# Five group loops written out in full, or kept as a loop over turns of three groups

## The chip, the cores and the metric

The kernel runs on one core of a Trainium2 chip. The metric is the device time of one execution in microseconds (us). The kernel before takes 13859.05 us, the median of three runs (13852.17 to 13884.47).

## The reference

Four graph layers over 12500 nodes with 128 features and 212500 edges (sorted by destination), each applied to `relu(layernorm(x))` and added to `x`. Cut to what the loops around the change compute:

```
gat_conv, twice:  e = leaky_relu(alpha_src[src] + alpha_dst[dst]);  softmax over the edges of one dst
                  out = segment_sum(alpha[:, None] * h[src], dst)
transformer:      alpha = einsum(q[dst], k[src]) / 4;  softmax over the edges of one dst, 8 heads
                  agg = segment_sum(a[:, :, None] * v[src], dst)
max:              msgs = z[dst] @ Wd + z[src] @ Ws + edge_weight * ww + bm;  segment_max(msgs, dst)
mean:             segment_sum(h[src], dst) / max(count, 1)
```

So there are five passes over all edges: GAT, GAT, transformer, max, mean. Between them are six short stages over the nodes (matrix products and norms).

## The kernel before, in words

An edge pass cuts the 212500 edges into 1664 chunks of 128 edges. Sixteen chunks are a group (`G`), so there are `NG` = 104 groups; four chunks are a quad, and a group has four quads. Since edges are sorted by destination, the 128 edges of a chunk touch at most a window of 128 neighbouring nodes, whose sums stand as 128 columns of the tile `acc`, which stays on chip.

What each engine does for one chunk or quad:

- GpSimd (POOL) gathers: one indirect DMA per chunk brings the 128 source rows from device memory into `rows[slot]`. There are `SLOTS` = 3 buffers of a group each, so POOL can run three groups ahead; from the fourth group on it waits, quad by quad, for the semaphore that says that TensorE has used the old rows (`summed`, in the max pass `messages`). In four of the five passes this is `pool_gathers_in_line` (L1185), a Python loop of its own that writes out all 104 groups; in the transformer pass it is `pool_gathers` (L1171).
- TensorE (PE) multiplies the gathered rows by a one-hot matrix of the chunk (`hot`), which gives the chunk's contribution to its window in PSUM.
- VectorE (DVE) adds each window to `acc` at a column that it reads from the table `base` into a register (`load_bases`, L1198: a TENSOR_LOAD on the engine's sequencer), and computes the softmax's scores, running maxima and scales. An address made from such a register costs a small instruction of the sequencer (shown as FUSED_REGOPS in the profile and as ISA in the program's order).
- ScalarE (ACT) makes `hot` (GAT, transformer), or copies transposed maxima (max pass). It does nothing in the mean pass.
- SyncE (SP) issues the small loads of each group, and in the transformer pass the 16 windows of `q_rows` per group.

Engines are tied together by semaphores that only count up: group `g` waits for a value such as `g * QUADS + (j + 1)`. Each engine's program for a pass is a body over groups, handed to `groups_loop` (L145). There is no scheduler: the order is as written. `groups_loop` is called for SP, DVE, ACT and PE in the passes (L1248, L1337, L1369, L1398; L1468, L1570, L1628, L1696; `steps` in the max pass, L2098 to L2108, and L2124; L2401, L2448, L2464) and for POOL in `pool_gathers` (L1183). Bodies take `g` as a Python number or as a loop register: `uses` (L186), `wait` (L124) and `Chain` (L160) work with both.

Of the kernel before, what the change touches and what calls it, by code (L numbers as in the profile page):

```python
# [25 lines left out]
SLOTS = 3  # L26
# [16 lines left out]
def chunk_counts(E):  # L43

    groups = -(-E // GE)
    return groups * G, groups
# [24 lines left out]
def build(nc, t, out):  # L71
# [8 lines left out]
    NCH, NG = chunk_counts(E)  # L80
# [63 lines left out]

    def groups_loop(eng, body):  # L145

        for g in range(NG):
            body(g, g % SLOTS)

    def turns_loop(eng, turns, body):  # L150
# [1020 lines left out]
    def pool_gathers(pool, begun, idx_in, used, per_group, table, idx, rows, parts=1):  # L1171


        def body(g, slot):
            pool.wait_ge(idx_in[slot], (uses(g, slot) + 1) * 16)
            for k in range(G):
                if k % (G // parts) == 0:

                    wait_apart(pool, used, (g - SLOTS) * per_group + per_group * (k * parts // G + 1) // parts, (begun, 1))
                pool.indirect_dma_start(out=rows[slot][:, k, :], out_offset=None, in_=table[:, :],  # L1180
                                        in_offset=bass.IndirectOffsetOnAxis(ap=idx[slot][:, k:k + 1], axis=0)
                                        ).then_inc(rows_in[slot][k // QUAD], 16)
        groups_loop(pool, body)  # L1183
# [21 lines left out]
    def edges_gat(first):  # L1205


        with Phase() as ctx:
# [21 lines left out]
            with nc.Block() as block:  # L1230
                @block.sync
                def _(sp):
                    sp.dma_start(idx[:], src_idx).then_inc(idx_in, 16)
                    sp.dma_start(local[:], dst_local).then_inc(fixed_in, 16)
                    sp.dma_start(copies[:], last_local).then_inc(fixed_in, 16)
                    sp.dma_start(base[:], win_base.rearrange("(a c) -> a c", a=1)).then_inc(fixed_in, 16)
                    if first:
                        sp.wait_ge(begun, 1)
                        sp.dma_start(weight_row[0:E], t["edge_weight"]).then_inc(copied, 16)
                        sp.dma_start(weight_row[E:EP].rearrange("(a n) -> a n", a=1), pad_weight[:]).then_inc(copied, 16)  # L1240

                    def body(g, slot):
                        sm.load(sp, g, slot)
                        if first:
                            ap = chunk_starts(g)
                            by_head = bass.AP(ap.tensor, ap.offset, [list(ap.ap[0]), [0, HEADS], list(ap.ap[1])])
                            sp.dma_start(seg_start[ds(g * G, G), :, :], by_head).then_inc(copied, 16)
                    groups_loop(sp, body)  # L1248
                    if first:
                        sp.wait_ge(copied, 16 * (2 + NG))  # L1250
# [6 lines left out]
                def _(dve):  # L1257
# [77 lines left out]
                    pick_first(0, 0)  # L1335
                    pick_first(G, 1)
                    groups_loop(dve, lambda g, slot: body(g, slot, sums=not (isinstance(g, int) and g == 0)))  # L1337
                    body(NG, NG % SLOTS, scores=False)
                    at = load_bases(base, NG * G - QUAD, QUAD, DVE_ONLY)
# [1224 lines left out]
```

## Time and profile before

| | |
|---|---|
| median of 3 runs | 13859.05 us |
| the profiled execution | 13884.47 us, of which its span (first to last instruction) is 13882.6 us |
| instructions in the span | 159009 |
| busy: PE, PE weight loads, DVE, ACT, POOL | 58%, 44%, 51%, 31%, 60% |
| DMA | 69 GB/s over the span |

The profiled execution is the slowest of the three, 0.18% over the median. In the rows of the trace, the idle time of an engine before an instruction is put down to what released it. "issue" is idle time in which it waited for nothing that the profile shows. "remote" is a semaphore whose last update stands in the profile, but not close behind any instruction that makes such an update. An engine's name with a q (DVEq) is its sequencer: register, wait and branch instructions, not counted as busy.

### The profile page before, as it was taken

To read this page: it belongs to the slowest core of one execution; us is meant where nothing else is said; L and a number is where in the kernel's file an instruction comes from. 1 tells how busy PE (TensorE), PEld (TensorE's weight loads), DVE (VectorE), ACT (ScalarE), POOL (GpSimd) and SP (SyncE) were. 2 spreads that over 40 slices of the span, in tenths; PEclk is the share of its full clock that TensorE was granted. 3 is DMA by queue.
4 is the path that set the end of the run, shared out by engine and by line. 5 is a ranking of instruction groups with operands and counts; after the bars stand their busy time and mean duration, and the time that the engine had idled before them with its cause. 6 is when DMAs were issued, how large, how long until landed. Compare 5 with 4: busy or idle time off the path is not lost. (4 is left out here: it accounts for less than half of the span.)

```text
span 13882.6 us, 159009 instructions
## 1 busy us (share of the span) xinstructions
PE 8108.8 (58%) x37318; PEld 6117.8 (44%) x37318; DVE 7074.3 (51%) x26039; ACT 4317.5 (31%) x11172; POOL 8304.4 (60%) x8474
## 2 busy tenths in 40 slices
PE   4333333433333336666666669788888875555556
PEld 3332332422222336666666665466666652222224
DVE  4555555545444555665566664444444454343444
ACT  3444444444444444444444445111101120000000
POOL 3666666466666664555555542566666646666664
PEclk6555555555555557888888889676777776666666
DMA  3111111111111115444444433232233231111112
GB/s 69 27 27 27 27 27 27 37 27 27 26 26 27 27 27 148 124 122 121 122 122 124 122 107 86 86 91 90 90 91 91 88 115 46 47 46 47 46 47 68
DMA packets 773894, 951.98 MB, mean 69 GB/s; under 512 B 272562, under 2 KB 556674, under 8 KB 759480
## 3 DMA queue, kind: packets, MB, share of 16 engines
q0 software_dynamic: 292864, 549.20, 17.1%
q1 hardware_dynamic: 480104, 392.61, 9.5%
q8 instruction: 315, 5.16, 0.2%
q14 instruction: 611, 5.01, 0.1%
HBM read 859.74 MB, written 96.62 MB: 69 GB/s over the span
## 5 line engine op out<-in xcount | busy, mean ns | idle before, releaser
L1194 POOL DMA_INDIRECT rows<-table,idx x3328 | 3265.7, 981 | 1974.0 <-issue 926.9
L1180 POOL DMA_INDIRECT rows<-kv_rows,idx x1664 | 1607.8, 966 | 1229.4 <-PE window L1663 491.7
L1194 POOL DMA_INDIRECT rows<-zs_rows,idx x1664 | 1616.2, 971 | 839.0 <-issue 464.1
L1385 PE MATMUL window<-hot,rows 128*66 128x128 f32 x6656 | 1665.8, 424 | 747.7 <-issue 392.6
L1194 POOL DMA_INDIRECT rows<-h_rows,idx x1664 | 1625.4, 977 | 784.7 <-issue 473.0
L1294 DVE SCALAR_TENSOR_TENSOR acc<-acc,rescale,window 66x128 f32 x3328 | 1132.0, 340 | 1337.5 <-remote 1021.2
L1385 PEld LDWEIGHTS window<-hot,rows 128*66 128x66 f32 x6656 | 1288.5, 225 | 868.4 <-issue 438.1
L1359 ACT ACTIVATE hot<-hot,weight,minus 128x128 f32<-128x128 f32 x3328 | 1369.8, 482 | 909.5 <-remote 502.3
L1272 DVE SCALAR_TENSOR_TENSOR picked<-consts,local,acc 128x128 f32<-128x128 f32 x3328 | 1145.0, 344 | 407.8 <-issue 388.5
L2462 PE MATMUL window<-hot,rows 128*128 128x128 f32 x3328 | 719.3, 344 | 1034.6 <-issue 755.3
L2462 PEld LDWEIGHTS window<-hot,rows 128*128 128x128 f32 x3328 | 570.3, 240 | 1537.8 <-issue 1501.3
L2429 DVE TENSOR_TENSOR acc<-acc,window 128x128 f32 x1664 | 474.2, 285 | 1424.6 <-remote 848.6
L2147 DVE TENSOR_TENSOR_SCAN run_max<-start,run_max,message 128x512 f32<-128x512 f32 x416 | 531.9, 1279 | 1106.1 <-remote 796.6
L1352 ACT ACTIVATE hot<-consts,local 128x128 f32<-128x128 f32 x3328 | 1049.3, 385 | 0.0
L1510 DVE SCALAR_TENSOR_TENSOR acc<-acc,rescale,window 128x256 f32 x1664 | 792.4, 476 | 429.6 <-PE window L1663 303.3
L1650 PE MATMUL q_edge<-q_win,hot_T 128*128 128x128 f32 x3328 | 622.6, 347 | 561.4 <-DVE rows L1489 351.5
L2176 ACT ACTIVATE max_rows<-turned 128x512 f32<-128x512 f32 x416 | 248.5, 597 | 2245.6 <-remote 1382.7
L2196 PEld LDWEIGHTS message<-consts,rows 128*128 128x128 f32 x3328 | 573.1, 249 | 621.5 <-issue 614.1
L1662 PE MATMUL window<-hot,rows 128*128 128x128 f32 x3328 | 774.4, 321 | 101.6 <-DVE rows L1519 101.5
L1650 PEld LDWEIGHTS q_edge<-q_win,hot_T 128*128 128x128 f32 x3328 | 552.1, 251 | 603.7 <-ACT hot_T L1593 487.7
L2196 PE MATMUL message<-consts,rows 128*128 128x128 f32 x3328 | 714.1, 359 | 163.4 <-issue 155.7
L1663 PE MATMUL window<-hot,weight 128*128 128x128 f32 x3328 | 743.8, 311 | 0.0
(232 smaller groups left out, 13891.5 us busy)
## 6 DMA issues: line engine op xcount, KB each, us to landing
q_win<-q_rows SPq DMA_DIRECT2D x1664, 64.0 KB
start<-start_row SPq DMA_DIRECT2D x104, 1024.0 KB
rows<-table,idx POOLq DMA_INDIRECT x3328
rows<-kv_rows,idx POOLq DMA_INDIRECT x1664
rows<-zs_rows,idx POOLq DMA_INDIRECT x1664
rows<-h_rows,idx POOLq DMA_INDIRECT x1664
x<-xn SPq DMA_DIRECT2D x75, 224.0 KB
x<-x SPq DMA_DIRECT2D x75, 224.0 KB
```

Of the source, the lines that this page charges most:

```text
L1180: pool.indirect_dma_start(out=rows[slot][:, k, :], out_offset=None, in_=table[:, :], in_offset=bass.IndirectOffsetOnAxis(ap=idx[slot][:, k ...
L1194: pool.indirect_dma_start(out=rows[slot][:, k, :], out_offset=None, in_=table[:, :], in_offset=bass.IndirectOffsetOnAxis(ap=idx[:, g * G + ...
L1272: return nc.vector.scalar_tensor_tensor(picked[:, k % 2, :], iota, local[:, ds(c, 1)], acc[:, 1, ds(at, P)], ALU.is_equal, ALU.mult, accum ...
L1294: nc.vector.scalar_tensor_tensor(win, win, sm.rescale[slot][0:ROW1, k:k + 1], window[0:ROW1, k // QUAD, k % QUAD, :], ALU.mult, ALU.add).t ...
L1352: last = nc.scalar.activation(hot[j][:, n, :], iota, ACT.Abs, bias=local[:, ds(g * G + (j * QUAD + n), 1)], scale=-1.0)
L1359: last = nc.scalar.activation(hot[j][:, n, :], hot[j][:, n, :], ACT.Relu, bias=weight[slot][:, k:k + 1], scale=minus[slot][:, k:k + 1])
L1385: last = nc.tensor.matmul(window[0:ROW1, j, k % QUAD, :], rows[before][:, k, :], hot[j][:, k % QUAD, :], start=True, stop=True)
L1510: nc.vector.scalar_tensor_tensor(win, win, sm.rescale[slot][:, k:k + 1], window[:, k // PAIR % QUAD, k % PAIR, :].rearrange("f (a n) -> f ...
L1650: last = nc.tensor.matmul(q_edge[:, k, :], hot_T[j % 2][:, k, :], q_win[j % 2][:, k, :], start=True, stop=True)
L1662: nc.tensor.matmul(to[:, 0:P], rows[slot][:, k, C_IN:2 * C_IN], hot[slot][:, k, :], start=True, stop=True)
L2196: last = nc.tensor.matmul(message[j % 2][:, k * P:(k + 1) * P], rows[slot][:, j * QUAD + k, :], ident, start=False, stop=k == QUAD - 1)
L2462: nc.tensor.matmul(window[:, j, n, :], rows[slot][:, j * QUAD + n, :], hot[j][:, n, :], start=True, stop=True)
```

## The change

`groups_loop` wrote its body out 104 times. Now it writes out the first three groups and the last two, and puts the 99 in between into a loop of the chip (`Fori`) of 33 turns with three groups each. In it `g` is a register, and everything that is computed from `g` (semaphore values to wait for, columns, table rows) becomes arithmetic on the engine's own sequencer. At its end stand an addition and a compare-and-branch, on each engine that runs such a loop.

```diff
     def groups_loop(eng, body):
 
-        for g in range(NG):
+
+        turns = (NG - SLOTS - 1) // SLOTS
+        for g in range(SLOTS):
+            body(g, g)
+        with eng.Fori(0, turns) as i:
+            for slot in range(SLOTS):
+                body(i * SLOTS + (SLOTS + slot), slot)
+        for g in range(SLOTS * (turns + 1), NG):
             body(g, g % SLOTS)
```

Twenty loops come of it: five each on SP, DVE and PE, four on ACT, one on POOL (transformer). The loop bodies, in instructions as the program is built (a matrix product counts once here, while the chip executes a weight load and a matmul for each of its passes): DVE 383, 384, 306, 229, 296 in the five passes, where three groups written out had about 285, 285, 216, 162, 231; PE 101, 101, 290, 214, 89 (90, 90, 270, 192, 72); ACT 171, 171, 130, 38 (102, 102, 102, 24); SP 31, 31, 183, 20, 11 (15, 15, 147, 9, 3); POOL 75 (60).

VectorE in a GAT pass, at the head of a quad (`picked` is the score lookup of a chunk, `acc` the window's addition, `base` the table of windows). Before:

```order
L1200 TENSOR_LOAD base_3 x2
L1272 ISA
L1272 SCALAR_TENSOR_TENSOR picked_3,dst_score0_3<-consts_1,local_3,acc_1 128x128
L1294 ISA [waits added_3,summed_3]
L1294 SCALAR_TENSOR_TENSOR acc_1<-acc_1,rescale0_3,window_3 66x128
```

Now, in the loop:

```order
L1207 ISA
L1207 TENSOR_LOAD base_3
L1207 ISA
L1207 TENSOR_LOAD base_3
L1279 ISA
L1279 SCALAR_TENSOR_TENSOR picked_3,dst_score2_3<-consts_1,local_3,acc_1 128x128
L1297 REGISTER_ALU
L1301 ISA [waits added_3,summed_3]
L1301 SCALAR_TENSOR_TENSOR acc_1<-acc_1,rescale2_3,window_3 66x128
```

Nothing changed places; ahead of each table read stands an instruction that computes its address, and ahead of the wait one that computes the value waited for.

ScalarE in a GAT pass, the making of `hot` for the last quad of a group. Before, followed by the next group:

```order
L1352 ACTIVATE hot3_3<-consts_1,local_3 128x128 x4
L1359 ACTIVATE hot3_3<-hot3_3,weight2_3,minus2_3 128x128 x4
L1352 ACTIVATE hot0_3<-consts_1,local_3 128x128 x4
```

Now, at the end of a turn:

```order
L1359 ISA
L1359 ACTIVATE hot3_3<-consts_1,local_3 128x128
L1359 ISA
L1359 ACTIVATE hot3_3<-consts_1,local_3 128x128
L1361 REGISTER_ALU
L1366 ACTIVATE hot3_3<-hot3_3,weight1_3,minus1_3 128x128 x4
L151 REGISTER_ALU
L151 COMPARE_AND_BRANCH
```

Each activation that reads a column of `local` has an address instruction of its own ahead of it, and the turn ends in the branch.

## Rows read from the trace of the kernel before

**Rows 1.** Windows of the five edge passes: us, busy of each engine, PEclk, DMA share, GB/s.
```profile
160.00:2660.00 2500.00, 951.11 (x4151) 740.77 (x4152) 1279.76 (x6650) 1202.89 (x3430) 1631.85 (x1664) 0.52 0.16 27
2745.00:5282.00 2537.00, 950.48 (x4160) 739.17 (x4160) 1283.68 (x6667) 1204.25 (x3433) 1633.38 (x1664) 0.52 0.16 28
5452.00:8335.00 2883.00, 1937.77 (x12480) 1812.51 (x12480) 1732.20 (x4058) 1234.43 (x2913) 1607.80 (x1664) 0.82 0.43 120
8750.00:11240.00 2490.00, 2134.06 (x9152) 1549.77 (x9152) 1217.07 (x2489) 248.48 (x416) 1616.20 (x1664) 0.70 0.30 89
11375.00:13798.00 2423.00, 1248.49 (x4161) 611.77 (x4161) 983.68 (x3746) 0.00 (x0) 1625.27 (x1664) 0.66 0.18 46
```

**Rows 2.** POOL's groups by pass: busy us, mean ns, idle before and what ended it.
```profile
L1194 POOL DMA_INDIRECT rows<-table,idx x1664 | 1632.3, 981 | 993.5 <-issue 464.3 <-remote 246.8 <-DMA idx<-src_idx 159.1
L1194 POOL DMA_INDIRECT rows<-table,idx x1664 | 1633.4, 982 | 980.5 <-issue 462.6 <-PE window L1385 205.0 <-remote 189.9
L1180 POOL DMA_INDIRECT rows<-kv_rows,idx x1664 | 1607.8, 966 | 1229.4 <-PE window L1663 491.7 <-issue 435.7 <-DMA raw_src<-in_src 285.0
L1194 POOL DMA_INDIRECT rows<-zs_rows,idx x1664 | 1616.2, 971 | 839.0 <-issue 464.1 <-remote 325.8 <-PE message L2196 33.0
L1194 POOL DMA_INDIRECT rows<-h_rows,idx x1664 | 1625.4, 977 | 784.7 <-issue 473.0 <-remote 253.4 <-PE count L2463 40.9
```

**Rows 3.** Waits, max pass: waiting line, what it waited for, us, times, longest.
```profile
PEld message L2196 <- DMA rows<-zs_rows,idx: 6.6, 1, 6.6
```

**Rows 4.** Timeline of POOL, mean pass: start, us, idle before in brackets.
```profile
12018.53 0.95 POOL L1194 DMA_INDIRECT rows<-h_rows,idx  x1 [0.30 <-issue]
12019.79 0.95 POOL L1194 DMA_INDIRECT rows<-h_rows,idx  x1 [0.31 <-issue]
12024.20 0.95 POOL L1194 DMA_INDIRECT rows<-h_rows,idx  x1 [3.46 <-remote]
```

**Rows 5.** Timeline of PE's weight loads, same stretch.
```profile
12005.00 0.97 PEld L2462 LDWEIGHTS window<-hot,rows 128*128 128x128 f32 x8 [0.86 <-issue]
...
12010.94 0.71 PEld L2462 LDWEIGHTS window<-hot,rows 128*128 128x128 f32 x3 [3.91 <-issue]
...
12023.91 0.10 PEld L2463 LDWEIGHTS count<-hot,consts 128*1 128x1 f32 x2 [1.81 <-issue]
```

**Rows 6.** Lines L1272, L1200, L374 by themselves: ns min/median/max.
```profile
L1272 DVEq FUSED_REGOPS  x3328: 4/57/725, 170.2 to 5253.3; - x196
L1200 DVEq TENSOR_LOAD <-base x2912: 3/341/717, 169.6 to 13795.0; - x195
...
L374 SPq COMPARE_BRANCH  x1: 38/38/38, 154.3 to 154.3; - x1
```

**Rows 7.** Waits over the whole span.
```profile
DVE picked L1272 <- issue: 392.7, 836, 1.0
...
PEld message L2196 <- issue: 614.1, 697, 1.9
```

**Rows 8.** Timeline, first GAT pass: ScalarE's activations and VectorE's additions.
```profile
1500.80 1.26 ACT L1352 ACTIVATE hot<-consts,local 128x128 f32<-128x128 f32 x4
...
1518.34 0.34 DVE L1294 SCALAR_TENSOR_TENSOR acc<-acc,rescale,window 66x128 f32 x1
...
1518.87 0.34 DVE L1294 SCALAR_TENSOR_TENSOR acc<-acc,rescale,window 66x128 f32 x1
```

**Rows 9.** The page: the instruction queues among the DMA queues.
```profile
q8 instruction: 315, 5.16, 0.2%
q14 instruction: 611, 5.01, 0.1%
```

**Rows 10.** DMA issues of the first 160 us: KB each, median us to landing.
```profile
src_idx<-idx_out SPq DMA_DIRECT2D x3, 256.0 KB, 2.1
...
raw_src<-in_src SPq DMA_DIRECT2D x2, 256.0 KB, 5.0
```

## The prediction, made before the changed kernel was run

> **What bounds the kernel now.** I read the windows of the five edge passes first [rows 1]. They take 2500, 2537, 2883, 2490 and 2423 us, 12,833 of the 13,882.6 us of the span, and the change touches nothing outside them. No engine is full in any of them: the busiest, PE in the max pass, has 2134 of 2490 us. So I asked of each pass what POOL's 1664 gathers need and what they wait for [rows 2]. A gather is busy for 0.97 us on average and is followed by 0.30 us of issue [rows 4], so POOL alone needs 1632.3 + 464.3 = 2097 us in the first GAT pass, and 2043 to 2098 us in the others. The rest is waiting. Leaving out the wait for `idx` at a pass's start, POOL idles, waiting for someone to free a buffer, for 993.5 - 464.3 - 159.1 = 370 us in the first pass, 205.0 + 189.9 = 395 in the second, 491.7 + 285.0 = 777 in the transformer, 325.8 + 33.0 = 359 in the max and 253.4 + 40.9 = 294 in the mean pass: 2195 us in all. The other way round there is nearly no wait: in the max pass PE's loads waited for gathered rows once, for 6.6 us [rows 3]. So the rows are there and the engines behind POOL are late. POOL needs 20 us for a group and a group takes 23 to 28 (2423/104 to 2883/104); what slows PE, DVE or ACT can reach the time.
>
> It does not reach it in full. In the mean pass PE loads the eight weights of a quad in 0.97 us; a quad later it gets three loaded at 12010.94 and is done with the eight only at 12023.91 [rows 5], 13 us for one quad, with every instruction short. POOL issued gathers all the while, stopped at 12020.7 for want of a free buffer, and started again at 12024.20 [rows 4]. PE crawls while POOL issues, and runs again when POOL stands. A stall of DVE or PE that falls into a crawl costs nothing, one that falls into the fast stretch delays the freeing of buffers. With crawls of 13 us in a group of 23 I take one half as the share that is paid, with 0.3 and 1 as ends.
>
> **Part one: arithmetic in the sequencers.** Per turn of three groups the five DVE loops have about 98, 98, 90, 67 and 65 instructions more than three groups written out, 418; times 33 turns that is 13,800, at 57 ns [rows 6] 787 us if none were hidden. Most is hidden. In a dense stretch DVE starts an addition each 0.53 us (1518.34 to 1518.87 [rows 8]), with two sequencer instructions of 57 ns and two dispatches in it; a third fits. ACT starts its four activations 0.29 us apart (1.26 us for four with the last one's 0.385 in it [rows 8]); an address instruction fits as well. What is open already is the head of a quad, where the table is read before anything can be issued: 392.7 us over 836 quad heads of the two GAT passes, 0.47 us each [rows 7], mostly the two TENSOR_LOADs of 341 ns [rows 6], which overlap other work in part. There the loop adds two address instructions: 836 x 2 x 0.057 = 95 us. In the other three passes it adds an address and a register instruction at each of 3 x 416 heads, about 0.1 us together: 125 us. That is 220 us of DVE's time; half is 110. Ends: 0, were each hidden behind the instruction that runs, and 787.
>
> **Part two: the branch back.** 33 turns in five passes are 165 turns, and each of SP, DVE, PE and (in four passes) ACT takes a branch per turn. No row shows a taken backward branch. The nearest rows on both sides: a compare-and-branch that goes on costs 38 ns [rows 6], and if the loop's head has to be fetched again, that is a DMA, whose time from issue to landing was 2.1 us for one kind of block and 5.0 for another [rows 10]. That code is fetched during the run is seen in the page: 315 packets with 5.16 MB and 611 with 5.01 MB [rows 9], so 16 KB and 8 KB each; over 159,009 instructions that is 64 bytes apiece, so 256 and 128 instructions. The DVE loops, 229 to 384 instructions and in GAT 48 accumulator reads more, are longer than either block; PE's have 40 matmuls and 40 weight loads a group in GAT (4151 and 4152 over 104 groups [rows 1]), so 240 instructions a turn and up, in the transformer 720. So both leave the block in which they began, and I take a fetch per turn, at 2.1 us, the lower of the two landings, since a block of code is small. SP's fetch I cost at nothing: it works a group or more ahead of use. ACT's too: it has waits of its own in each group. Without that cover each would add as much as DVE's. DVE and PE: 165 x 2 x 2.1 = 693 us; half is 346. Ends: 165 x 2 x 0.038 x 0.3 = 4 us, and 165 x 2 x 5.0 = 1650 us.
>
> A rule bears on this, of the Trainium skill's page "Runtime: NRT & Kernel Launch", section "Instruction fetch mechanics": an engine holds 32 KiB of code (PE 128 KiB), fetched in 16 KiB blocks in order, and a taken branch to a place outside the held window stalls for a fetch. By it only the GAT loops of DVE come near the limit and PE's never do; the second term would be 346 / 2 or less, the sum 280. The packets of 8 KB here are not what it says of block sizes, so I let the rows decide. The page "Advanced Engine Details and Errata", section "Control Flow Timing", has a compare-and-branch at about 108 ns: by it alone, without fetches, the term would be under 20 us.
>
> **Part three: POOL in the transformer.** Its loop has 75 instructions where 60 stood for three groups; each waits once per quad, and POOL waits 777 us there anyhow. Its 33 branches at 2.1 us are 69 us; POOL sits on no path while it waits for buffers, and its time to issue again is what counts: I take 0, with 69 as the other end.
>
> **Sum.** 110 + 346 + 0 = 456 us on the profiled execution's 13,884, so 14,340. That execution was 25 us over the median; against 13,859 the same step gives 14,315. I say 14,320.
>
> **Rivals.**
>
> *Covered: no change.* The loops stay in the engines' code memory, the branch costs 38 ns, and the address arithmetic runs while the engines work. For it: the slack in dense stretches [rows 8], the crawls in which nothing counts [rows 5]. Against it: POOL's 2195 us of waits [rows 2] say that the engines behind it are on the path. Time: 13,859 plus 4 to 40, about 13,880.
>
> *Dear branches: much slower.* A fetch queues behind the gathers in the same DMA engines and takes 5 us, and since the five engines wait for each other in a ring, most of it is paid: 1650 x 0.75 + 110 = 1350 us, 15,200. For it: two separate engines stop at separate times, and the GAT passes are one long chain of DVE, PE and ACT. Against it: DMA is busy only 0.16 to 0.43 of these passes [rows 1], so queues are short.
>
> *Fetching less: faster.* Now 926 packets of code come in beside the gathers [rows 9], and PE stops 697 times between weight loads of the max pass without a wait, 614.1 us together [rows 7]. If these stops are code that comes late, and the loop keeps its code, they go. It decides at more than one saved us per turn over the branch. PE's 614.1 us, paid at one half, are 307: 13,550. Against it: PE's blocks are 315 in the whole run, and 697 stops in one pass can't be block ends; POOL, whose code is not changed in four passes, would have such stops too, and has a steady 0.30 us.
>
> **How the numbers follow.** Forecast 0.50 (its own range 14,050 to 14,750: the terms at 0.3 and at 0.9 paid), covered 0.15, dear 0.17, faster 0.08; the last 0.10 lie between covered and forecast, where only DVE's fetches or only the arithmetic is paid, 13,910 to 14,050. Two tenths left out: 0.08 for faster and a part of covered below, 0.07 above. The range is 13,870 to 15,200. A measurement of this kernel tells 0.3%, 42 us, from no change. Faster by more: 0.08. Within: 0.13, which is covered without its end. Slower: 0.79.
>
> **What would show it.** In the new profile the instruction queues' packets: some 900 still if each turn fetches, under 200 if code stays. DVE's first instruction after L151's branch has an idle time before it of some 2 us, put down to issue, 33 times per pass, as has PE's. "DVE picked <- issue" grows from 0.47 to about 0.6 us per quad. POOL's time for a gather and its 0.30 us stay; its waits grow from 2195 by about the whole loss. I am wrong if POOL's waits don't grow, if branches show gaps below 0.5 us or above 5, or if the loss sits in one pass instead of spreading as the turns do, 60 to 130 us in each.

## The result, and the profile after: 2.9% slower, in the two GAT passes

The changed kernel takes 14,260.7 us (median of four runs, 14,251.2 to 14,273.8), the kernel before 13,862.7 us beside it: a ratio of 1.0286, 95% interval 1.0268 to 1.0304. The prediction said 14,320 us. The sum was near, but its parts were not: two of its three terms don't stand, as the experiments show. The profiled execution took 14,246 us against 13,884, 362 us more.

The page of the changed kernel, its two instruction queues (packets, MB):

```profile
q14 instruction: 782, 6.41, 0.1%
q8 instruction: 49, 0.80, 0.0%
```

Against [rows 9], q8 falls from 315 packets to 49 and q14 rises from 611 to 782. q8's 16 KB packets are TensorE's: they are 315 in every run below whose TensorE code is written out, and 49 in every one with TensorE's five loops. So its turns are not fetched again. Of the other engines VectorE fetches its turns of the GAT passes again: q14 has 766 packets in experiment 1, whose only loops these are, and 661 in experiment 3, where the same body stands 33 times and nothing jumps back.

The windows of the five passes (us, busy of PE, PEld, DVE, ACT, POOL with their instructions, PEclk, DMA share, GB/s):

```profile
158.00:2825.00 2667.00, 939.81 (x4099) 729.13 (x4099) 1302.05 (x6615) 1186.82 (x3384) 1603.75 (x1663) 0.52 0.14 25
2930.00:5646.00 2716.00, 961.70 (x4163) 747.54 (x4164) 1318.90 (x6661) 1204.27 (x3433) 1594.40 (x1664) 0.52 0.14 26
5811.00:8663.00 2852.00, 1899.25 (x12464) 1744.93 (x12464) 1749.84 (x4049) 1232.02 (x2913) 1605.30 (x1664) 0.85 0.43 121
9088.00:11583.00 2495.00, 2082.71 (x9104) 1521.39 (x9105) 1211.66 (x2472) 246.58 (x413) 1641.74 (x1664) 0.72 0.29 88
11724.00:14160.00 2436.00, 1214.98 (x4163) 615.59 (x4164) 1061.19 (x3746) 0.00 (x0) 1623.95 (x1664) 0.69 0.18 46
```

Beside [rows 1] the two GAT passes are 167 and 179 us longer, the transformer pass 31 us shorter, the other two 5 and 13 us longer (the ends of a window are chosen by eye, within some 10 us). Busy times change by under 4%, but for VectorE's in the mean pass (1061 us against 984): nobody has much more work, they wait more. POOL's gathers by pass, with the idle time before them and its releasers:

```profile
L1201 POOL DMA_INDIRECT rows<-table,idx x1663 | 1604.2, 965 | 1049.0 <-issue 453.0 <-PE window L1392 404.4 <-remote 191.7
L1201 POOL DMA_INDIRECT rows<-table,idx x1664 | 1594.4, 958 | 1199.3 <-issue 456.6 <-PE window L1392 426.7 <-remote 196.1
L1187 POOL DMA_INDIRECT rows<-kv_rows,idx x1664 | 1605.3, 965 | 1211.2 <-PE window L1670 444.4 <-issue 418.9 <-DMA raw_src<-in_src 331.3
L1201 POOL DMA_INDIRECT rows<-zs_rows,idx x1664 | 1641.7, 987 | 827.2 <-issue 448.5 <-remote 295.6 <-PE message L2203 67.4
L1201 POOL DMA_INDIRECT rows<-h_rows,idx x1664 | 1624.0, 976 | 798.4 <-issue 473.5 <-remote 268.9 <-PE count L2470 39.3
```

POOL's waits for a free buffer (PE's product or "remote") are 596, 623, 776, 363 and 308 us, where [rows 2] gave 370, 395, 777, 359 and 294. Of the 471 us more, 454 are in the GAT passes. Its gathers and their issue took 95 us less, which gives some back.

What the branch itself does stands at line L151 (ns min/median/max):

```profile
L151 SPq COMPARE_BRANCH  x165: 2/15/718, 266.9 to 14059.7; - x165
L151 PEldq COMPARE_BRANCH  x165: 76/208/232, 337.0 to 14129.6; - x165
L151 DVEq COMPARE_BRANCH  x165: 1/68/722, 346.9 to 14138.7; - x165
L151 ACTq COMPARE_BRANCH  x132: 40/45/45, 335.0 to 11556.5; - x132
```

The next instruction of the engine follows at once on TensorE (in every pass) and after 0.1 to 0.2 us on ScalarE. On VectorE the median pause behind the branch is 0.03 us in the GAT passes, 0.23 in the max pass, 2.0 in the mean pass and 3.2 in the transformer pass. One of those in the transformer pass, where the branch stands at 6100.69 (VectorE's timeline: start, us, and in brackets the idle time before):

```profile
6100.58 0.48 DVE L1517 SCALAR_TENSOR_TENSOR acc<-acc,rescale,window 128x256 f32 x1
6104.21 0.69 DVE L1496 TENSOR_TENSOR rows<-rows,q_edge 128x512 f32<-128x512 f32 x1 [3.15 <-issue]
```

So the pauses are where the time did not grow, and where it grew there is no pause. The GAT passes show something else. The timeline of 8 us at the end of a turn of VectorE:

```profile
1490.58 0.35 DVE L1279 SCALAR_TENSOR_TENSOR picked<-consts,local,acc 128x128 f32<-128x128 f32 x1 [2.62 <-issue]
1491.18 0.94 POOL L1201 DMA_INDIRECT rows<-table,idx  x1 [0.30 <-issue]
1492.43 0.94 POOL L1201 DMA_INDIRECT rows<-table,idx  x1 [0.30 <-issue]
1493.68 0.94 POOL L1201 DMA_INDIRECT rows<-table,idx  x1 [0.30 <-issue]
1494.97 0.34 DVE L1301 SCALAR_TENSOR_TENSOR acc<-acc,rescale,window 66x128 f32 x1 [4.02 <-issue]
...
1497.52 1.14 POOL L1201 DMA_INDIRECT rows<-table,idx  x1 [2.91 <-remote]
...
1498.20 0.16 DVE L1340 COPY rescale<-small 128x16 f32<-128x16 f32 x1
...
1498.39 0.49 ACT L1366 ACTIVATE hot<-hot,weight,minus 128x128 f32<-128x128 f32 x1 [9.19 <-DVE rescale L1340]
```

And the long sequencer instructions of VectorE between 1491 and 1497 us, line by line:

```profile
L1207 DVEq TENSOR_LOAD <-base x1: 700/700/700, 1491.2 to 1491.2; - x1
L1279 DVEq FUSED_REGOPS  x1: 700/700/700, 1492.6 to 1492.6; - x1
L1297 DVEq ALU_OP  x1: 700/700/700, 1494.2 to 1494.2; - x1
L1301 DVEq FUSED_REGOPS  x1: 726/726/726, 1496.4 to 1496.4; - x1
```

A register instruction that takes 0.04 to 0.1 us elsewhere takes 0.70 us here, one about every 1.5 us, and between a pick at 1490.6 and the addition behind it at 1495.0 VectorE stands for 4 us. ScalarE has waited 9.19 us for `rescale`, which comes behind two more such pairs. When POOL has no free buffer and stops (at 1494.6), VectorE is at full speed again some 2.5 us later. Counted over the trace, such slow instructions (0.64 to 0.76 us) of VectorE are 685 and 738 in the two GAT passes, and 2 and 9 in the kernel before. The mean pass has 987 of them, against 57 before, and is 13 us longer: a slow instruction is not by itself a cost.

The trace also says when they come. Take a row of gathers that follow each other without a pause of 0.6 us. Of VectorE's sequencer instructions in the GAT passes that start in the first 6 us of such a row, 31 of 8,394 are slow; from 7.5 to 16.5 us into it, 1,051 of 1,812; more than 2.5 us after the end of POOL's latest gather, none of 2,501. Some five gathers in a row come before the slow stretch, and it ends soon after them.

The crawl that the prediction saw on TensorE in the mean pass [rows 5] looks like the same thing on another engine: its weight loads start 2.1 us apart, three times 0.70. That is an inference. No sequencer instruction of TensorE in that pass took 0.64 to 0.76 us.

### The profile page after: what moved, and what is told of

The parts are those of the page before. It is cut to its first block and busy times, and to the rows that moved or that the text cites. A ratio compares the mean times of both kernels' runs of the same rounds, so it can differ in the third digit from the quotient of the medians.

```text
span 14244.2 us, 186720 instructions
## 1 busy us (share of the span) xinstructions
PE 8002.5 (56%) x37318; PEld 6036.3 (42%) x37318; DVE 7240.1 (51%) x26040; ACT 4314.7 (30%) x11172; POOL 8259.8 (58%) x8474
## 5 line engine op out<-in xcount | busy, mean ns | idle before, releaser
L1201 POOL DMA_INDIRECT rows<-table,idx x3328 | 3199.7, 961 | 2404.1 <-issue 909.6
L1279 DVE SCALAR_TENSOR_TENSOR picked<-consts,local,acc 128x128 f32<-128x128 f32 x3328 | 1148.6, 345 | 1541.6 <-issue 1510.1
L2469 PE MATMUL window<-hot,rows 128*128 128x128 f32 x3328 | 678.7, 366 | 1217.6 <-DVE hot L2077 909.0
L1657 PE MATMUL q_edge<-q_win,hot_T 128*128 128x128 f32 x3328 | 564.2, 322 | 621.1 <-ACT hot_T L1600 323.5
L1669 PE MATMUL window<-hot,rows 128*128 128x128 f32 x3328 | 766.6, 318 | 144.5 <-DVE rows L1526 103.3
L2221 PE MATMUL window<-hot,max_rows 128*128 128x128 f32 x3328 | 625.9, 349 | 342.1 <-issue 129.6
L1657 PEld LDWEIGHTS q_edge<-q_win,hot_T 128*128 128x128 f32 x3328 | 486.0, 224 | 679.1 <-issue 432.2
```

Source lines behind the costliest of these rows:

```text
L1279: return nc.vector.scalar_tensor_tensor(picked[:, k % 2, :], iota, local[:, ds(c, 1)], acc[:, 1, ds(at, P)], ALU.is_equal, ALU.mult, accum ...
L1657: last = nc.tensor.matmul(q_edge[:, k, :], hot_T[j % 2][:, k, :], q_win[j % 2][:, k, :], start=True, stop=True)
L1669: nc.tensor.matmul(to[:, 0:P], rows[slot][:, k, C_IN:2 * C_IN], hot[slot][:, k, :], start=True, stop=True)
L2469: nc.tensor.matmul(window[:, j, n, :], rows[slot][:, j * QUAD + n, :], hot[j][:, n, :], start=True, stop=True)
```

## The experiments

In all of them `groups_written` is the loop of the kernel before (104 groups written out), `groups_loop` that of the change; a call site takes one or the other. "Beside" is the median of the kernel before, run next to them on the same chip: 13,730 us for the first four, 13,865 for the next four, 13,728 for the three after. A ratio's 95% interval stands in brackets.

**1. VectorE's loop in the GAT passes alone.**

```diff
-groups_loop(sp, body)              # and 17 others
+groups_written(sp, body)
 groups_loop(dve, lambda g, slot: ...)     # edges_gat
```

> Only VectorE's loop in the two GAT passes is a loop; the other 18 loops are written out as before. Theory A (the loss is VectorE's own, in the GAT passes: there 1424 of its register, load and wait instructions take about 0.70 us each in the changed kernel, 7 in the kernel before): the whole loss of some 400 us comes with this one engine and pass, 14,200 to 14,300 us, and POOL's waits for a free buffer in the GAT passes stay near 1219 us. Theory B (as predicted: VectorE and TensorE both lose at each turn, in every pass alike): a fifth or less of the loss, 13,860 plus 60 to 100 us. Theory C (several engines together, through code fetches that disturb each other): in between, 14,000 to 14,100.

Measured: 13,902 us, 1.0129 (1.0112 to 1.0146). 172 us more than beside, under half of the loss. The times in the theories go by 13,859 us for the kernel before, 130 us over this chip's. Lowered by that, theory C has 13,870 to 13,970, and the run lies there; A (14,070 and up) and B (up to 13,830) do not fit. C's reason, code that is fetched, is what experiment 3 tries.

**2. All loops but that one.**

```diff
-groups_loop(dve, lambda g, slot: ...)     # edges_gat
+groups_written(dve, lambda g, slot: ...)
```

> The complement: VectorE's loop in the two GAT passes is written out, the other 18 are loops. Theory A: no loss left, 13,830 to 13,900 us, and the slow (0.7 us) sequencer instructions of VectorE in the GAT passes are gone. Theory B: four fifths of the loss stay, 14,150 or more. Theory C: 14,000 to 14,100.

Measured: 13,906 us, 1.0126 (1.0109 to 1.0143). Theory A, that VectorE is all of it, falls; so does B's four fifths. The two halves are 2.55% together, the whole, on another chip, was 2.86%: they add up nearly, with intervals of 0.17 to 0.18 on each. The second half is in the GAT passes too: POOL's gathers there run for 2523 and 2552 us from first to last, as with VectorE's loop alone (2526 and 2550), while the max and mean passes are within 13 us of each other in the two.

**3. The same arithmetic without a jump back.**

```diff
-with eng.Fori(0, turns) as i:
-    for slot in range(SLOTS):
+for t in range(turns):
+    with eng.Fori(t, turns, turns) as i:      # runs once
+        for slot in range(SLOTS):
```

> As the run with only VectorE's GAT loops, but each of the 33 turns is a loop of its own that runs once: the addresses are computed from a register as in a loop, and no branch ever jumps back. If the loss is the arithmetic of VectorE's sequencer, this costs the same as the loop, within 60 us of it, and shows the slow instructions (some 1400 of 0.7 us). If it is the jump back and the code that it has to fetch again, it is at 13,870 to 13,950.

Measured: 13,884 us, 1.0117 (1.01 to 1.0134), 18 us below experiment 1 and not told from it by four runs of each. The jump and the code it fetches are not most of what VectorE's GAT loop costs; what stands in its body is, 154 us of 172.

**4. VectorE written out in all passes.** To experiment 2's edit comes:

```diff
-groups_loop(dve, body)       # transformer, max and mean pass
+groups_written(dve, body)
```

> VectorE's loops are written out in all five passes, so its instructions are those of the kernel before; SP, TensorE, ScalarE and POOL keep theirs. Against the run with all loops but VectorE's GAT ones it tells what VectorE's loops cost in the other three passes, where a jump back is followed by 3.2 us (transformer) and 2.0 us (mean pass) of standing still: Theory A says nothing there, both within 30 us of each other; the prediction's step two (half of 2 us per turn) says that this run is some 100 us (half of 33 x (3.2 + 2.0 + 0.2) us = 90) faster.

Measured: 13,871 us, 1.0098 (1.0081 to 1.0115), 34 us less than experiment 2. The pauses of 3.2, 2.0 and 0.2 us behind 99 jumps are 180 us of VectorE's time. About a fifth was paid (the spread of the runs leaves some 10 to 55 us for the 34), and the arithmetic of three passes is in it as well.

**5 to 7. One engine's GAT loop at a time: ScalarE, TensorE, SyncE.** Each is experiment 1 with the one `groups_loop` at another engine's call site of `edges_gat`.

> Only ScalarE's loop in the two GAT passes is a loop, the other 19 are written out. The runs before this one split the loss: 172 us with VectorE's GAT loops alone, 175 us with all the others, both in the GAT passes. Theory ACT (the second half is ScalarE's address instruction ahead of each of its 3328 x 2 activations): 1.007 to 1.012 of the kernel before. Theory SP and theory PE: within 0.3% of it.

Measured: 13,983 us, 1.0079 (1.0052 to 1.0105).

> Only TensorE's loop in the two GAT passes is a loop. Theory PE (its turn of three groups and the 208 ns branch disturb the chain of VectorE, TensorE and ScalarE): 1.007 to 1.012. Theory ACT and theory SP: within 0.3% of the kernel before, or slightly faster, since TensorE's 315 packets of code fall to 49.

Measured: 13,817 us, 0.9963 (0.9949 to 0.9977): faster.

> Only SyncE's loop in the two GAT passes is a loop; it adds some 1000 register instructions in a pass, of which 350 to 420 take 0.7 us. Theory SP (these slow instructions take turns with those of the other engines and hold them up, though SyncE itself is early): 1.007 to 1.012. Theory ACT and theory PE: within 0.3%.

Measured: 14,008 us, 1.0099 (1.0072 to 1.0127).

Theories ACT and SP both hold, theory PE falls. ScalarE and SyncE, which the prediction costed at nothing, cost 110 and 140 us, and TensorE, to which it gave half of its second term, gains 50. In sum 1.4%, where experiment 2 had 1.26%. Whether it is the arithmetic or the jump in these two loops was not tried; what stands behind ScalarE's 66 jumps, 0.1 to 0.2 us each, is too short for it. SyncE's loop acts at a distance. The waits of the first GAT pass in the kernel with SyncE's loop (who for whom: us, times, longest):

```profile
ACT hot L1371 <- remote: 398.2, 98, 8.6
POOL rows L1206 <- PE window L1397: 281.9, 75, 8.0
```

in the one with TensorE's:

```profile
ACT hot L1371 <- remote: 188.7, 43, 7.7
POOL rows L1206 <- PE window L1397: 108.2, 33, 8.0
```

and in the kernel before:

```profile
ACT hot L1359 <- remote: 195.3, 45, 7.9
```

ScalarE, whose code is the same in all three, waits some 200 us more for signals whose update the profile doesn't show close behind an instruction that gives them ("remote"), and POOL waits for the window products behind it.

**8. More instructions, and nothing that hangs on them.**

```diff
 for k in range(G):
+    for _ in range(2):
+        dve.reg_alu(spare, spare, other, ALU.add)
...
     if adds:
+        for _ in range(2):
+            dve.reg_alu(spare, spare, other, ALU.add)
         add(*adding, at[k % QUAD])
```

> Everything written out as in the kernel before; VectorE in the GAT passes has 4962 register additions more, two for each edge chunk, whose results nobody uses. No address depends on them and nothing is fetched again, there is only more of straight code. If what VectorE's GAT loop costs is the number of its sequencer instructions (6554 more cost 172 us): 4962 / 6554 x 172 = 130 us, 1.0095. If it is that addresses and waits now hang on registers that are computed just ahead of use: under 40 us, 1.003.

Measured: 13,871 us, 1.0006 (0.9992 to 1.0021). The 4962 of the expectation were counted in the program; in the trace VectorE's sequencer has 4,152 instructions more by the end of the GAT passes (14,088 against 9,936), as many of the additions were joined to an address instruction. They made 671 and 698 slow instructions of VectorE in the two passes, nearly as many as the loop has, and cost nothing that can be told. So neither a fixed price for each sequencer instruction nor one for each slow one fits: at the loop's 172 us for 6,503, the 4,152 would have cost 110 us. (But 4,152 are fewer than 6,503; a number from which on they are paid is not excluded.)

**9 and 10. The two kinds of arithmetic, apart.** Both start from experiment 3 and give the body a known number for one of the two uses of `g`.

```diff
-body(i * SLOTS + (SLOTS + slot), slot)
+known, register = (t + 1) * SLOTS + slot, i * SLOTS + (SLOTS + slot)
+body(register, slot, known)       # 9: waits by register, places known
+body(known, slot, register)       # 10: waits known, places by register
```

> Only VectorE's code of the GAT passes is changed: in 99 of its 104 groups the values that its waits compare with are computed from a register (one ALU instruction ahead of most additions), its addresses stay known numbers. Nothing jumps back. Theory waits (the 1.0117 to 1.0129 of VectorE's GAT loop comes from waits whose value is in a register): 1.009 to 1.013. Theory addresses: within 0.3% of the kernel before. The run with 4962 unused additions was at 1.0006, so the number of instructions alone accounts for nothing that can be told.

Measured: 13,732 us, 1.0004 (0.9994 to 1.0014).

> The other half: addresses of VectorE's GAT code from a register, also those of the two table loads at the head of each quad, the waits against known numbers. Theory waits: within 0.3% of the kernel before. Theory addresses (each quad's head waits for register, load and address in a row, which the trace shows as 0.47 us of issue before the quad in the kernel before and 1.2 us in the changed one): 1.009 to 1.013.

Measured: 13,722 us, 0.9991 (0.998 to 1.0002).

Each alone is free, both together are 1.0117 (experiment 3, on another chip). Both theories fall: the cost is not a sum over kinds of instructions. It has a slack, which either half fits into. By the traces the waits add 4,646 sequencer instructions, the places 1,990 and both 6,374, so these runs don't tell whether the slack is used up by the two kinds together or by their number.

**11. TensorE's loops alone, in all five passes.**

```diff
-groups_loop(dve, body)       # and all that are not TensorE's
+groups_written(dve, body)
 groups_loop(pe, body)
```

> A version that may beat both kernels: TensorE's loops in all five passes, everything else written out. TensorE's GAT loops alone were at 0.9963. If what they gain is TensorE's code, which no longer comes in during the pass (315 packets of 16 KB fell to 49 with all loops), the other three passes gain as well: 0.990 to 0.994. If the gain is particular to the GAT passes, where TensorE, ScalarE and VectorE wait for each other in a ring: 0.995 to 0.998. Above 1.000 if the three others lose by their added wait instructions.

Measured: 13,697 us, 0.9979 (0.9967 to 0.999), a version that beats both kernels, the one before by 0.2%; with TensorE's GAT loops alone, on another chip, it was 0.4%. The range for "particular to the GAT passes" holds. TensorE's packets of code are 49 here and 249 in experiment 6 and 315 before, so the gain does not follow them.

**12. POOL without its gathers in one pass.** The changed kernel, with `rows` set to zero by POOL in the first GAT pass, so that this pass computes with rows of zeros. One execution.

```diff
+if not gathers:                   # first GAT pass
+    nc.gpsimd.memset(rows[slot][:, k, :], 0.0).then_inc(zeros_in[slot][k // QUAD], 16)
+    continue
 pool.indirect_dma_start(out=rows[slot][:, k, :], ...)
```

> The changed kernel with all its loops; in the first GAT pass alone POOL sets each block of rows to zero instead of gathering it, so that pass computes with rows of zeros; the second GAT pass gathers as before, with the same loops on the other engines. Theory G (the 0.70 us that a register, load or wait instruction of VectorE and SyncE takes in part of a GAT pass comes with POOL's gathers, and the late steps of the ring are made of these): the first pass has under 30 such instructions of VectorE where the second has some 740, and the step from TensorE's last softmax product to VectorE's weights is 2 us in the first and 8 to 9 us in the second. Theory L (the loop itself makes them, by its registers or by code that is fetched in each turn): both passes have 650 or more, and the step is above 5 us in both. By Theory G the first pass takes 104 x 15 to 20 us = 1600 to 2100 us where the second stays at 2670; by Theory L it is above 2200.

Its windows of the two GAT passes:

```profile
155.00:1840.00 1685.00, 923.18 (x4088) 723.88 (x4088) 1277.80 (x6606) 1182.98 (x3373) 169.63 (x1664) 0.53 0.03 8
1949.00:4570.00 2621.00, 937.89 (x4076) 728.56 (x4077) 1295.32 (x6578) 1176.94 (x3358) 1602.17 (x1664) 0.52 0.15 26
```

Their waits, first pass:

```profile
POOL rows L1208 <- PE window L1401: 1497.2, 404, 37.3
DVE picked L1288 <- issue: 370.0, 441, 3.9
...
ACT hot L1375 <- DVE rescale L1349: 144.6, 103, 1.5
```

and second pass:

```profile
DVE picked L1288 <- issue: 748.3, 555, 6.6
...
ACT hot L1375 <- DVE rescale L1349: 584.4, 73, 9.2
```

The other engines do the same work in 1685 us that takes them 2621 beside the gathers. VectorE has 0 slow instructions in the first pass and 714 in the second, SyncE 2 and 459; VectorE's longest register instruction on the pick's line took 0.12 us in the first, 0.92 in the second. ScalarE never waits over 1.5 us for the weights, where it waits up to 9.2. The step from TensorE's last softmax product to VectorE's weights (A in the table below) is 1.9 and 7.0 us, for 2 and 8 to 9 by theory G. Theory G holds: the slow stretches come with POOL's gathers. It also shows that neither side alone fills a GAT pass: POOL needs 2097 us for its gathers, the other engines, with their loops, 1685 us without them, and the first GAT pass took 2500 in the kernel before.

## The ring of a group, in all runs

The last table was worked out from the traces: means over groups 10 to 99 and both GAT passes, in us. "Group" is the time of a group. Then come, within it, the step from TensorE's last softmax product to VectorE's `rescale` (A), from there to the fourth product of the first window quad, which frees the first buffer for POOL (B), and their sum. "Slow" is the number of VectorE's sequencer instructions of 0.64 to 0.76 us in each of the two passes. The chips of experiments 1 to 4 and 9 to 12 run the kernel before 1% faster than the other one, so a "group" of theirs stands against some 23.6. The two rows of experiment 12 are its second and its first GAT pass.

```
kernel                          ratio    group    A      B     A+B    slow
before                          1        23.85   1.88   9.28   11.2   2, 9
6  TensorE's GAT loops          0.9963   23.66   1.97   8.83   10.8   8, 9
11 TensorE's loops              0.9979   23.48   1.88   9.32   11.2   3, 5
10 places by register           0.9991   23.56   2.28   8.18   10.5   401, 347
9  waits by register            1.0004   23.67   2.99   7.93   10.9   737, 722
8  unused additions             1.0006   23.89   3.87   7.75   11.6   671, 698
5  ScalarE's GAT loop           1.0079   24.60   1.92  12.86   14.8   86, 62
7  SyncE's GAT loop             1.0099   24.58   1.87  12.97   14.8   74, 94
3  both by register, no jump    1.0117   24.32   5.14   7.95   13.1   775, 794
2  all but VectorE's GAT loop   1.0126   24.41   1.77  13.36   15.1   19, 17
1  VectorE's GAT loop           1.0129   24.46   6.44   7.63   14.1   764, 718
after                           1.0286   25.71   8.72   6.27   15.0   685, 738
12 after, with gathers          -        25.23   7.04   7.20   14.2   714
12 after, without               -        16.21   1.93   5.07    7.0   0
```

Groups take 23.5 to 23.9 us where A and B are up to 11.6 together, and 24.3 to 25.7 where they are 13.1 and more. Up to some 11.6 us a longer A is taken back by a shorter B: additions in experiment 8 add 2.0 us to A and lose 1.5 in B. Beyond, POOL waits longer for the first buffer. I read that as the slack which each half of the arithmetic fits into (A of 3.0 and 2.3) and both together (5.1) do not; it rests on the pattern of the table, no run sets A or B by itself. The sum tells whether a group gets longer, not by how much: experiment 2 and the changed kernel have 15.1 and 15.0, and groups 0.8 and 1.9 us longer. The slack is reached from two sides: VectorE's loop lengthens A, by slow instructions in the chunks ahead of `rescale`; the loops of ScalarE and SyncE lengthen B, by signals that arrive late. The cause in B is an inference. What was shown is that it grows with either loop, and ScalarE's waits for "remote" with it.

## Why the prediction came out as it did

**The time** came out near (14,320 against 14,261), and **what bounds the kernel** was right: POOL's waits grew by 471 us, more than the 398 us that were lost. But of the sum 110 + 346 + 0 the terms were these:

- *Part two, the branch back, 346 us.* This step failed. The jump costs VectorE's GAT loops some 18 us, not told from nothing (experiment 3 against 1), and TensorE no time that shows: its loops gain 0.2 to 0.4%. The step from "both leave the block in which they began" to "a fetch per turn" is not what happens: TensorE's turns are not fetched again, VectorE's are (q14 from 611 to 782 packets), but with a median pause of over 0.3 us only in the transformer and mean passes; experiment 4 found 34 us for the pauses and arithmetic of VectorE's loops in three passes together.
- *Part one, arithmetic, 110 us, of VectorE alone.* The mechanism was right in kind and mis-sized: 48 of the 110 us, half of 95, were for the GAT passes, and VectorE's arithmetic there is worth 161 us by itself (1.0117 of 13,730). A number of instructions by 57 ns, half paid, was the wrong rule for it: 4,152 and 4,646 more of them were free in experiments 8 and 9, 6,374 in experiment 3 were not. An instruction takes 0.04 to 0.1 us, or 0.70 late in a row of gathers, and by the table it counts only beyond the slack of the ring. [Rows 6] held a sign of it: the longest of the two kinds took 725 and 717 ns, beside the medians of 57 and 341 that were used.
- *SyncE and ScalarE "at nothing".* This missed 140 and 110 us, more than VectorE's part. That SyncE works ahead, as the step said, did not make its loop free: ScalarE's waits for "remote" doubled.
- *"A stall of DVE or PE that falls into a crawl costs nothing."* [Rows 5] had shown TensorE at 13 us for a quad beside POOL's gathers, and I took such a crawl for a cover. On VectorE in the GAT passes more instructions make more crawl, as over half of those late in a row of gathers take 0.7 us and not 0.06. Experiment 8 shows that such a crawl can still be free, and experiment 3 that it need not be.
- *Part three, POOL in the transformer, 0 us.* Right: its waits there are 776 us against 777, with its 33 jumps.
- *The spread.* A loss of "60 to 130 us in each" pass was forecast, and one that sits in a single pass named as a sign of being wrong. It sits in two: 454 of 471 us of waits, with 17 in the other three.
- *The markers.* The pauses of about 2 us were seen on VectorE in two passes of five and never on TensorE; gaps below 0.5 us, a sign of being wrong, on both in the GAT passes and on ScalarE. "DVE picked <- issue" was to go from 0.47 to 0.6 us per quad; it went from 392.7 us over 836 stops to 1510.1 us over 1205, 1.25 us each. Packets: 831, near the "some 900 still if each turn fetches", from one queue that fell and one that rose.
- *Its own range.* Of this it says "the terms at 0.3 and at 0.9 paid". These give 13,859 + 274 and + 822 us, 14,133 to 14,681, and not the 14,050 to 14,750 that were stated. The result lies in both.
- *The rival of fetching less* was given 0.08. It holds for one engine: TensorE's loops are faster. But experiment 11 speaks against its reason, since 200 packets fewer than in experiment 6 brought no more.

That a term for jumps of 346 us that were hardly paid stood in for VectorE's arithmetic beyond its 110 us and for ScalarE's and SyncE's loops was luck, not a reading. The Trainium skill, "Runtime: NRT & Kernel Launch", section "Instruction fetch mechanics", says that a taken branch whose target isn't in the window of code that an engine holds waits for a fetch, and gives TensorE four times the room of the others. For TensorE the trace agrees (315 packets to 49, no pause behind 165 jumps); the prediction had weighed this rule and set it aside for the size of the packets, and would have had its second term nearer with it. For VectorE length alone does not order the pauses: some 427 instructions a turn in the GAT passes with 0.03 us, 303 in the transformer pass with 3.2 us (counts from the trace: 14,786 x 3 / 104, and 10,525 x 3 / 104).

## What to carry to other kernels

Ask of a loop not only what the jump costs, but what each number that it turns into a register costs at the place where the engines wait for each other. A count times a duration is no price: look for the slack of the ring, and count the sequencer instructions of every engine, also of those that run ahead, where POOL issues gathers in a long row. Look at the longest of a kind in the trace and not at its median alone. And roll up engines one at a time: the loops of all engines together were 2.9% slower, those of TensorE 0.2 to 0.4% faster.

## What the runs showed of the hardware that I had not expected

- Beside POOL's indirect DMAs a register, load or semaphore instruction of VectorE or SyncE can take 0.70 us in place of 0.04 to 0.35; with a memset in place of each gather VectorE has no such instruction in 1685 us and SyncE two, against 714 and 459 in the next pass. They come from some 6 us after the start of an unbroken row of gathers until some 2.5 us after its end.
- The more sequencer instructions VectorE has in the first GAT pass, the more are slow: 2 of 4,860 in the kernel before, 401 of 5,861 in experiment 10, 671 of 6,931 in experiment 8, 764 of 8,101 in experiment 1. It is no property of all engines: none of ScalarE's took over 0.1 us in the passes of the changed kernel, and in its transformer pass, while 686 of SyncE's were slow, VectorE had none. What decides who is hit stays open.
- An engine that has nothing urgent to do can delay the others' signals: SyncE's GAT loops alone raised ScalarE's waits for "remote" signals in the first pass from 195.3 to 398.2 us, and the kernel's time by 0.99%. By which path was not tried.
- A taken backward branch takes (medians) 208 ns on TensorE with nothing behind it, 45 ns and 0.1 to 0.2 us on ScalarE, and 68 ns on VectorE with 0.03 to 3.2 us behind it, in an order that the loops' lengths don't explain.
- Why TensorE's loop is faster is open too. Its code comes in less, but by experiment 11 that alone does not explain it.
